# Fifteen tiles ahead of the edges, the last tiles mixed two turns behind, rank products in the middle of a turn, and first weights split by chunk

## The chip, the core and the metric

One core of one Trainium2 chip runs the whole kernel. The metric is the device time of one execution in microseconds (us); lower is better. The engines are TensorE (PE, with its weight loads PEld), VectorE (DVE), ScalarE (ACT), GpSimd (POOL) and SyncE (SP, which here only issues DMAs). Each has its own queue of instructions and works it off in order; semaphores tie the queues together.

## What is computed

A graph layer and a mixture-of-experts layer over 10,000 rows of 512 values, each with a residual. In the kernel the rows are 79 tiles of 128 rows.

```python
def _L0_gnn_ref(x, w1, w2, w3, b1, b2, b3, edge_row, edge_col, edge_val):
    support = x @ w1
    trans = x @ w2 + b2
    gate = jax.nn.sigmoid(x @ w3 + b3)
    msgs = support[edge_col] * edge_val[:, None]
    agg = jax.ops.segment_sum(msgs, edge_row, num_segments=n)
    out = jax.nn.relu(agg + b1)
    return trans + gate * (out - trans)
...
    gate_logits = jnp.einsum('bsd,de->bse', x, Wg)
    topv, topi = jax.lax.top_k(gate_logits, K)      # K = 2 of 8 experts
    w = jax.nn.softmax(topv, axis=-1)
    for e in range(n_experts):
        h = jax.nn.silu(jnp.einsum('bsd,df->bsf', x, W[e])) * jnp.einsum('bsd,df->bsf', x, V[e])
        y = y + gw[..., e:e + 1] * jnp.einsum('bsf,fd->bsd', h, W2[e])
...
x = x + _L0_gnn_ref(_layernorm(x, axis=-1), L0_gnn_w1, L0_gnn_w2, L0_gnn_w3, L0_gnn_b1, L0_gnn_b2, L0_gnn_b3, src, dst, edge_weight)
x = x + _L0_ffn_ref(_layernorm(x, axis=-1)[None], L0_ffn_Wg, L0_ffn_W, L0_ffn_V, L0_ffn_W2)[0]
```

There are 5,000 edges, padded to 40 tiles of 128.

## The kernel before

Every engine's program is written out by hand, so the order in which the loops are written is the order of each queue. Each float32 operand of a large product is split into a rounded high part and the rest (`_hi`, `_lo`), and a product of a tile is three matmuls for each of four chunks of 128 columns, 12 in all. A tile of rows needs two such products: the gate (`gate_product`, with w3) and the transform (`trans_product`, with w2). Each has a single bank of PSUM, which DVE reads into `gate_in` (L994) and `trans` (L1004).

The program has five stages.

1. **Start.** w3 and w2 are loaded, DVE sums their four chunks (L964, L966), PE turns the sum into a column mean (L1362), DVE subtracts it (`centred`, L972), ACT makes the high part (L762), and DVE the low part (L939). A weight is handled as one tensor of 128x2048. The mean of w2 comes ahead of all products in PE's queue.
2. **Tiles ahead of the edges.** The first `FIRST` = 9 tiles run through both products (`ahead` on DVE). With each, SP loads the tile after next (`load_tile`: 256 KB of rows and 256 KB of transposed rows), fills 1 MB of the accumulator `agg` in memory with b1 (`fill`, L420, 20 fills in all), and stores 512 KB of results (`store_lead`, L433: the gate, and a base, which DVE reads back in stage 4). The fills that are left, 8 of them, follow after the ninth tile.
3. **Edges.** 40 tiles of edges, with 20 more tiles of rows among them, one product behind each edge tile. POOL gathers source rows (L548) and adds the messages into `agg` (L588), one after another, and its queue waits for all fills ahead of the first (L634). With the third edge tile SP writes 4.4 MB of blank slots (L471). The tiles up to here, `LEADS` = `FIRST` + 20 = 29, are the leads.
4. **Turns.** The other 50 tiles have a turn each. Turn i computes tile LEADS + i, and it mixes (the sum with `agg`, ReLU and gate) the tile computed in the turn before, and in 29 of the turns also a lead, so that all 79 tiles are mixed. A mix is DVE's (L1166 for a lead, L1170 and L1174 for others), then POOL's addition into the ring `x1` of `X1_RING` = 6 buffers (L656), SP's store of it (L493), ACT's squares, PE's transposes (L1348) and logits (L1418). Four mixes make a group: DVE finds each row's class of experts (`classes`, L1206 last), POOL counts members (L677), PE ranks them (`ranks`, L1428, L1429, L1431), DVE makes slot numbers (`slots_of`), and POOL writes four tiles of slots (L689, `put_slots`). `ranks(g)` stands at the end of the turn, two turns after the group was closed. Turns 2 to 18 also prepare the experts' weights. After the last tile come four short turns without products.
5. **Pages.** The rows sorted by class are 106 pages, each through the experts. Ahead of it POOL blanks `page_meta` and ten page buffers (L711 to L715), gathers the table (L721) and then the first pages.

## Time and profile before

| | us |
|---|---|
| median of 3 runs | 1314.19 (1313.08 to 1316.95) |
| the profiled execution, its own time | 1312.21 |
| its span (first to last instruction) | 1310.5 |
| PE busy | 1148.1 (88%) |
| DVE busy | 968.3 (74%) |
| POOL busy | 828.0 (63%) |
| stages 1 and 2 end (gate of tile 8 read) | 81.4 |
| stage 3 ends (gate of tile 28 read) | 373.7 |
| stage 4: gate of tile 29 to gate of tile 78 | 390.9 to 833.1 |
| stage 5 begins with the gather of the table | 865.9 |

A stage is best read by the times at which DVE reads the gate product of a tile (L994), since there is one for each tile. The shares of busy time are means over stages with different limits: stage 5 makes up a third of the span and is the same in both kernels.

### The profile page before, as it was taken

To read this page: it belongs to the slowest core of one execution; us is meant where nothing else is said; L and a number is where in the kernel's file an instruction comes from. 1 tells how busy PE (TensorE), PEld (TensorE's weight loads), DVE (VectorE), ACT (ScalarE), POOL (GpSimd) and SP (SyncE) were. 2 spreads that over 40 slices of the span, in tenths; PEclk is the share of its full clock that TensorE was granted. 3 is DMA by queue.
4 is the path that set the end of the run, shared out by engine and by line. 5 is a ranking of instruction groups with operands and counts; after the bars stand their busy time and mean duration, and the time that the engine had idled before them with its cause. 6 is when DMAs were issued, how large, how long until landed. Compare 5 with 4: busy or idle time off the path is not lost. (4 is left out here: it accounts for less than half of the span.)

```text
span 1310.5 us, 23588 instructions
## 1 busy us (share of the span) xinstructions
PE 1148.1 (88%) x6486; PEld 974.3 (74%) x6486; DVE 968.3 (74%) x2293; ACT 550.6 (42%) x1421; POOL 828.0 (63%) x1013
## 2 busy tenths in 40 slices
PE   5887799999979899799998999819999999999997
PEld 3676678777767777687787877718888888888885
DVE  5573788888838987977877877616777777777776
ACT  2332333333325655555555655403334333343342
POOL 3752776777655787777788788853555555455553
PEclk9888899999999999899998988859999999999998
DMA  9999667676667756755666565112333333333200
GB/s 312 347 375 335 142 155 178 148 175 158 144 140 252 224 183 193 205 163 193 190 177 216 183 203 184 67 40 88 114 119 121 118 120 121 117 119 117 76 20 2
DMA packets 106812, 213.97 MB, mean 163 GB/s; under 512 B 19394, under 2 KB 24514, under 8 KB 106688
## 3 DMA queue, kind: packets, MB, share of 16 engines
q1 hardware_dynamic: 77792, 149.66, 35.5%
q0 software_dynamic: 28896, 62.79, 18.6%
q8 instruction: 61, 1.00, 0.3%
q14 instruction: 63, 0.52, 0.1%
HBM read 126.65 MB, written 99.91 MB: 173 GB/s over the span
## 5 line engine op out<-in xcount | busy, mean ns | idle before, releaser
L1343 PE MATMUL bank<-w_hi,xT_hi 128*128 128x512 f32 x632 | 268.9, 425 | 17.6 <-DVE gate_in L994 11.9
L1343 PE MATMUL bank<-w_lo,xT_hi 128*128 128x512 f32 x632 | 258.1, 408 | 0.0
L1343 PE MATMUL bank<-w_hi,xT_lo 128*128 128x512 f32 x632 | 257.9, 408 | 0.0
L744 POOL DMA_INDIRECT out_rows<-page_out,row_of x106 | 107.5, 1014 | 182.1 <-DVE page_out L1321 163.7
L1496 PE MATMUL bank<-wV_parts,pageT_hi 128*128 x848 | 212.7, 341 | 1.9 <-DVE pageT_lo L939 1.8
L1498 PE MATMUL bank<-wV_parts,pageT_lo 128*128 x848 | 189.5, 223 | 0.0
L1498 PEld LDWEIGHTS bank<-wV_parts,pageT_lo 128*128 128x128 f32 x848 | 164.2, 194 | 0.0
L1496 PEld LDWEIGHTS bank<-wV_parts,pageT_hi 128*128 128x128 f32 x848 | 161.5, 190 | 2.7 <-issue 2.7
L1343 PEld LDWEIGHTS bank<-w_hi,xT_hi 128*128 128x128 f32 x632 | 125.9, 199 | 46.8 <-DVE gate_in L994 13.5
L1343 PEld LDWEIGHTS bank<-w_hi,xT_lo 128*128 128x128 f32 x632 | 125.6, 199 | 29.0
L1343 PEld LDWEIGHTS bank<-w_lo,xT_hi 128*128 128x128 f32 x632 | 126.1, 200 | 24.4 <-issue 0.5
L732 POOL DMA_INDIRECT page_x<-x_rows,row_of x106 | 108.6, 1024 | 42.1 <-issue 33.3
L588 POOL DMA_INDIRECT agg<-messages_out,target x40 | 65.8, 1644 | 86.5 <-DVE target L1103 39.7
L689 POOL DMA_INDIRECT slots<-meta,slot_i x79 | 89.5, 1133 | 35.4 <-issue 17.8
L939 DVE TENSOR_TENSOR xT_lo<-xT_in,xT_hi 128x512 fp32r<-128x512 f32 x79 | 79.9, 1012 | 34.4 <-ACT xT_hi L768 34.1
L915 ACT ACTIVATE sig<-z,tables 128x128 f32<-128x128 f32 x106 | 42.6, 402 | 143.6 <-DVE z L1294 143.6
L939 DVE TENSOR_TENSOR hT<-bank,hT 64x256 fp32r<-64x256 f32 x106 | 45.3, 428 | 77.9 <-ACT hT L921 77.9
L542 POOL TENSOR_TENSOR a_rs<-a_ve,minus_half 128x1 f32<-128x1 f32 x79 | 56.8, 719 | 65.0 <-ACT a_ve L774 41.9
L1514 PE MATMUL bank<-wO_hi,hT 128*128 x212 | 94.4, 445 | 0.0
L908 ACT ACTIVATE z_low<-bank 128x256 f32<-128x256 f32 x106 | 40.8, 385 | 110.7 <-PE bank L1498 110.7
L1418 PEld LDWEIGHTS bank<-wg_c,x1T 128*128 128x128 f32 x632 | 80.1, 196 | 7.4 <-ACT x1T L859 3.5
L1514 PE MATMUL bank<-wO_lo,hT 128*128 x212 | 84.0, 396 | 0.0
(182 smaller groups left out, 2811.9 us busy)
## 6 DMA issues: line engine op xcount, KB each, us to landing
agg<-b_all SPq DMA_DIRECT2D x20, 1024.0 KB, 6.3
xT_in<-in_xT SPq DMA_DIRECT2D x79, 256.0 KB, 3.2
x_in<-in_x SPq DMA_DIRECT2D x79, 256.0 KB, 3.0
agg_in<-agg SPq DMA_DIRECT2D x79, 256.0 KB, 4.4
x_rows<-x SPq DMA_DIRECT2D x79, 256.0 KB, 6.2
...
slots<-page_meta SPq DMA_DIRECT2D x1, 4480.0 KB, 25.4
```

Source lines behind the costliest of these rows:

```text
L542: nc.gpsimd.tensor_tensor(a_rs[t % 2][:, :], a_ve[t % 2][:, :], minus_half[:, 0:1], ALU.pow).then_inc(a_rstd, 1)
L588: pool.indirect_dma_start(out=agg, out_offset=bass.IndirectOffsetOnAxis(ap=target[:, k:k + 1], axis=0), in_=edge_msg[k % EDGE_SLOTS], in_o ...
L689: pool.indirect_dma_start(out=slots, out_offset=bass.IndirectOffsetOnAxis(ap=slot_i[:, q, j:j + 1], axis=0), in_=meta[:, q, j, :], in_offs ...
L732: pool.indirect_dma_start(out=page_x[s % PAGE_RING][:, :], out_offset=None, in_=x1_rows, in_offset=bass.IndirectOffsetOnAxis(ap=row_of[:, ...
L744: pool.indirect_dma_start(out=out, out_offset=bass.IndirectOffsetOnAxis(ap=row_of[:, s:s + 1], axis=0), in_=page_out[s % 3][:, :], in_offs ...
L915: nc.scalar.activation(sig[s % 2][:, :, :], z[s % 2][:, :, 0:FE], ACT.Sigmoid, scale=tables[:, 1, s:s + 1]).then_inc(sig_rdy, 1)
L939: nc.vector.tensor_tensor(out, whole, f32(high), ALU.subtract).then_inc(done, 1)
L1343: last = nc.tensor.matmul(ps, a[:, c, :], b[:, c, :], start=n == 0, stop=n == len(terms) - 1)
L1418: last = nc.tensor.matmul(p_lg[b % 2][:, 0:NE], x1T[b % 2][:, c, :], wg_c[:, c, :], start=c == 0, stop=c == C - 1)
L1496: nc.tensor.matmul(out_hi_lo, hi[:, c, :], weights[:, bass.ds(pair[e] * 2 * P, 2 * P)], start=c == 0, stop=False)
L1498: done = nc.tensor.matmul(out_hi_lo[:, 0:P], lo[:, c, :], weights[:, bass.ds(pair[e] * 2 * P, P)], start=False, stop=c == C - 1)
L1514: done = nc.tensor.matmul(p_y[s % 2][:, :], hT[s % 2][:, e, :], wOp[b][:, bass.ds(pair[e], 1), :].rearrange("p a d -> p (a d)"), start=n = ...
```

## The change

- `FIRST` is 15 instead of 9. Six tiles move from the turns to stage 2; LEADS becomes 35, and 44 turns are left for the same 79 mixes.
- A tile computed in a turn is mixed two turns later instead of one, and `trans` has three buffers for that; the last turn mixes two tiles. `X1_RING` falls from 6 to 5.
- `ranks(g)` moves from the end of the turn (two turns after the group closed) to between gate product and transposes of the turn after (three turns behind).
- w3 and w2 are centred and split in chunks of 128x512, and the products of tile 0 wait for one chunk each. Their means go to other banks. The later weights are handled as before.
- The blanking for the pages moves from the end of POOL's turns to DVE: `page_meta` and seven buffers in turn 20, the other three after the turns.

Core of the diff:

```diff
-FIRST = 9
-X1_RING = 6
+FIRST = 15
+X1_RING = 5
+EARLY_PAGES = 7
...
-        if i > 0:
+        if i > 1:
+            now.append(LEADS + i - 2)
+        if i == TURNS:
             now.append(LEADS + i - 1)
...
-            pool.wait_ge(w_lo, WOB + 1)
-            nc.gpsimd.memset(page_meta[:, :], 0.0).then_inc(blank_rdy, 1)
-            for i in range(PAGE_RING):
-                nc.gpsimd.memset(page_x[i][:, :], 0.0).then_inc(blank_rdy, 1)
-            pool.wait_ge(blank_rdy, 3)
...
+            def chunks_hi(w):
+                for c in range(C):
+                    act_e.wait_ge(chunk_centred, C * w + c + 1)
+                    nc.scalar.activation(w_parts[w][0][:, c, :], stage[STAGED[w]][:, c, :], ACT.Copy).then_inc(chunk_hi, 1)
...
+            def chunks_split(w):
+                dve.wait_ge(w_mean, CENTRED.index(w) + 1)
+                chunk_centre(w, 0)
+                for c in range(1, C):
+                    chunk_centre(w, c)
+                    chunk_low(w, c - 1)
+                chunk_low(w, C - 1)
...
             def trans_bias(t):
                 dve.wait_ge(trans_ps, t + 1)
-                if t - 2 < LEADS:
-                    after(dve, kept, t - 1)
+                if t - 3 < LEADS:
+                    after(dve, kept, t - 2)
                 else:
-                    dve.wait_ge(base_rdy, t - 1)
-                    dve.wait_ge(diff_rdy, t - 1 - LEADS)
+                    dve.wait_ge(base_rdy, t - 2)
+                    dve.wait_ge(diff_rdy, t - 2 - LEADS)
...
-            centred(W3)
+            xT_low(0)
+            chunks_split(W3)
+            chunks_added(W2)
             a_moments_of(0)
-            chunks_added(W2)
-            weight_lo(W3)
-            xT_low(0)
-            centred(W2)
+            chunks_split(W2)
             a_moments_of(1)
-            weight_lo(W2)
...
-            ahead(6)
+            for t in range(6, FIRST - 2):
+                ahead(t)
...
+                if i == BLANK_IN:
+                    wait_parts(dve, WOB)
+                    nc.vector.memset(page_meta[:, :], 0.0).then_inc(blank_rdy, 1)
+                    for p in range(EARLY_PAGES):
+                        nc.vector.memset(page_x[p][:, :], 0.0).then_inc(blank_rdy, 1)
...
                 if t < TILES:
                     gate_product(t)
+                for g in closed_in(i - 3):
+                    ranks(g)
                 for b in mixed_in(i - 1):
                     x1_transpose(b)
                 if t < TILES:
                     trans_product(t)
                 for b in mixed_in(i - 1):
                     logits(b)
-                for g in closed_in(i - 2):
-                    ranks(g)
```

The order of instructions at the places that matter. PE's queue at its beginning, before; `messages_out` holds the sum of the chunks, `w` is w3, and the wait `w_lo` is for all of it:

```order
L1362 MATMUL bank<-messages_out,one_over_D 128x512 [waits w_sum,memset_done]
L1362 MATMUL bank<-messages_out,one_over_D 128x512 [waits w_sum]
L1343 MATMUL bank<-w_hi,xT_hi 128x512 [waits xT_lo,w_lo]
L1343 MATMUL bank<-w_lo,xT_hi 128x512
L1343 MATMUL bank<-w_hi,xT_lo 128x512
```

and now:

```order
L1399 MATMUL bank<-messages_out,one_over_D 128x512 [waits w_sum,memset_done]
L1399 MATMUL bank<-messages_out,one_over_D 128x512 [waits w_sum]
L1410 MATMUL bank<-w_hi,xT_hi 128x512 [waits chunk_lo,xT_lo]
L1410 MATMUL bank<-w_lo,xT_hi 128x512
L1410 MATMUL bank<-w_hi,xT_lo 128x512
L1410 MATMUL bank<-w_hi,xT_hi 128x512 [waits chunk_lo]
```

The first product waits chunk by chunk, and both means stay ahead of it. DVE's queue at the same place, before:

```order
3 L972 TENSOR_TENSOR stage0<-stage0,bank0 128x2048 [waits w_mean]
4 L980 BN_STATS a_st<-x_in0 128x6 [waits x_ld0]
5 L983 BN_AGGR a_mv0<-a_st 128x2 [waits a_stats]
6 L964 TENSOR_TENSOR messages_out<-stage1 128x1024 [waits stage_ld1]
7 L966 TENSOR_TENSOR messages_out<-messages_out 128x512 [waits w_pairs]
8 L939 TENSOR_TENSOR w3_lo<-stage0,w3_hi 128x2048 [waits w_hi]
```

and now, with `stage0` holding w3 and `stage1` holding w2:

```order
4 L989 TENSOR_TENSOR stage0<-stage0,bank2 128x512 [waits w_mean]
5 L989 TENSOR_TENSOR stage0<-stage0,bank2 128x512
6 L951 TENSOR_TENSOR w3_lo<-stage0,w3_hi 128x512 [waits chunk_hi]
7 L989 TENSOR_TENSOR stage0<-stage0,bank2 128x512
8 L951 TENSOR_TENSOR w3_lo<-stage0,w3_hi 128x512 [waits chunk_hi]
9 L989 TENSOR_TENSOR stage0<-stage0,bank2 128x512
10 L951 TENSOR_TENSOR w3_lo<-stage0,w3_hi 128x512 [waits chunk_hi] x2
11 L976 TENSOR_TENSOR messages_out<-stage1 128x1024 [waits stage_ld1]
```

The sum of w2, on which the second mean waits, now stands behind all of w3's split. Last, PE's queue around the ranks of a group in a turn, before:

```order
L1418 MATMUL bank<-wg_c,x1T 128x8 [waits lg_sb,x1T_sb]
L1418 MATMUL bank<-wg_c,x1T 128x8 x3
L1428 MATMUL bank<-member,behind_r 128x112 [waits member_rdy,slot_rdy]
L1429 MATMUL bank<-slot,ones 128x112
L1431 MATMUL bank<-earlier_of,ones 128x112 [waits counted]
L1343 MATMUL bank<-w_hi,xT_hi 128x512 [waits xT_lo,gate_sb]
```

and now:

```order
L1380 MATMUL bank<-w_hi,xT_lo 128x512
L1470 MATMUL bank<-member,behind_r 128x112 [waits member_rdy,slot_rdy]
L1471 MATMUL bank<-slot,ones 128x112
L1473 MATMUL bank<-earlier_of,ones 128x112 [waits counted]
L1385 MATMUL bank<-ident,x_1 128x128 [waits x1T_sb,x1_rdy]
```

The three rank matmuls stand a turn later, behind a gate product, and the waits `member_rdy` (DVE) and `counted` (POOL) ask for work of the turn before.

## Rows read from the trace of the kernel before

**Rows 1.** Windows: stretch and length, then busy us (instructions) of each engine, granted clock, DMA share, GB/s.

```profile
60.00:80.00 20.00, 20.00 (x88) 16.36 (x88) 15.05 (x33) 6.19 (x14) 14.06 (x15) 0.97 0.97 359
...
565.00:830.00 265.00, 249.18 (x1347) 212.33 (x1347) 210.99 (x528) 151.59 (x456) 215.52 (x240) 0.95 0.60 188
```

**Rows 2.** Timeline of DVE: start, length; the gates of tiles 7, 8, 12, 28, 29, 78.

```profile
74.72 0.74 DVE L994 SCALAR_TENSOR_TENSOR gate_in<-bank,a_rs,b_all 128x512 f32<-128x512 f32 x1
...
81.40 0.74 DVE L994 SCALAR_TENSOR_TENSOR gate_in<-bank,a_rs,b_all 128x512 f32<-128x512 f32 x1
...
160.03 0.75 DVE L994 SCALAR_TENSOR_TENSOR gate_in<-bank,a_rs,b_all 128x512 f32<-128x512 f32 x1
...
373.69 0.75 DVE L994 SCALAR_TENSOR_TENSOR gate_in<-bank,a_rs,b_all 128x512 f32<-128x512 f32 x1 [2.67 <-PE bank L1343]
...
390.94 0.75 DVE L994 SCALAR_TENSOR_TENSOR gate_in<-bank,a_rs,b_all 128x512 f32<-128x512 f32 x1
...
833.13 0.74 DVE L994 SCALAR_TENSOR_TENSOR gate_in<-bank,a_rs,b_all 128x512 f32<-128x512 f32 x1
```

**Rows 3.** Timeline of PE in turns: where gate products or ranks begin.

```profile
612.54 0.49 PE L1343 MATMUL bank<-w_hi,xT_hi 128*128 128x512 f32 x1
...
619.43 0.49 PE L1343 MATMUL bank<-w_hi,xT_hi 128*128 128x512 f32 x1
...
627.62 0.30 PE L1428 MATMUL bank<-member,behind_r 128*128 128x112 f32 x1
```

**Rows 4.** Waits from 398 to 830 us: us in total, times, longest.

```profile
PE bank L1431 <- POOL earlier_of L677: 21.4, 17, 5.0
...
PE bank L1428 <- DVE member L1206: 10.6, 6, 3.3
```

**Rows 5.** DMA issues: count, KB each, median us from issue to landing.

```profile
agg<-b_all SPq DMA_DIRECT2D x20, 1024.0 KB, 6.3
...
x_rows<-x SPq DMA_DIRECT2D x79, 256.0 KB, 6.2
...
slots<-page_meta SPq DMA_DIRECT2D x1, 4480.0 KB, 25.4
...
slots<-meta,slot_i POOLq DMA_INDIRECT x79, 4.8
```

**Rows 6.** Waits from 88 to 160 us, where the edges begin.

```profile
POOL agg L588 <- DMA agg<-messages_out,target: 20.5, 3, 8.4
POOL edge_x L548 <- issue: 17.6, 7, 16.6
```

**Rows 7.** Groups of POOL, 565 to 830 us: busy us, mean ns, idle before.

```profile
L689 POOL DMA_INDIRECT slots<-meta,slot_i x48 | 54.4, 1133 | 22.3 <-DVE slot_i L1228 11.1 <-issue 10.8 <-ACT a_ve L774 0.3
L565 POOL TENSOR_TENSOR base_gate<-trans,x_in 128x512 f32<-128x512 f32 x31 | 44.3, 1429 | 0.0
L656 POOL TENSOR_TENSOR x<-x,base_gate 128x512 f32<-128x512 f32 x30 | 42.1, 1402 | 3.3 <-DVE x L1174 1.9
...
L542 POOL TENSOR_TENSOR a_rs<-a_ve,minus_half 128x1 f32<-128x1 f32 x30 | 19.5, 650 | 13.0 <-DVE trans L1004 6.5 <-ACT a_ve L774 6.2
```

**Rows 8.** Timeline of POOL at the end of the turns.

```profile
858.35 0.96 POOL L689 DMA_INDIRECT slots<-meta,slot_i  x1 [0.31 <-issue]
...
859.77 4.74 POOL L713 MEMSET page_x<- 128x512 f32 x10
...
865.91 1.69 POOL L721 DMA_INDIRECT page_meta<-slots,page_i  x1 [1.14 <-issue]
```

**Rows 9.** Timeline of DVE: the second half of a mix, beside POOL's L565 and without it.

```profile
605.01 1.58 DVE L1174 TENSOR_TENSOR x<-x,base_gate 128x512 f32<-128x512 f32 x1
...
613.09 0.69 DVE L1174 TENSOR_TENSOR x<-x,base_gate 128x512 f32<-128x512 f32 x1
```

**Rows 10.** Timeline of DVE and PE in the start.

```profile
11.02 2.29 DVE L972 TENSOR_TENSOR stage<-stage,bank 128x2048 f32<-128x2048 f32 x1 [2.23 <-PE bank L1362]
...
28.15 0.39 PE L1343 MATMUL bank<-w_hi,xT_hi 128*128 128x512 f32 x1
```

More of the change, by code:

```diff
@@ L182, in gnn_experts_kernel @@
         gate_in = [sb(f"gate_in{i}", [P, D], F32, dense) for i in range(2)]
-        trans = [sb(f"trans{i}", [P, D], F32, dense) for i in range(2)]
+        trans = [sb(f"trans{i}", [P, D], F32, dense) for i in range(3)]
         keep = [sb(f"keep{i}", [P, D], F32, dense) for i in range(2)]
@@ L250, in gnn_experts_kernel @@
         w_centred = sem("w_centred")
+        chunk_centred = sem("chunk_centred")
+        chunk_hi = sem("chunk_hi")
+        chunk_lo = sem("chunk_lo")
         w_hi = sem("w_hi")
@@ L371, in loads_of, with wait_parts @@
             return sum(2 if v in (WOA, WOB) else C for v in range(w + 1) if STAGED[v] == STAGED[w])
+        def wait_parts(eng, w):
+            if w in (W3, W2):
+                eng.wait_ge(chunk_lo, C * (w + 1))
+            else:
+                eng.wait_ge(w_lo, w - W1 + 1)
         ADD_IN, MEAN_IN, CENTRE_IN = {2: WVA, 10: WVB}, {3: WVA, 11: WVB}, {4: WVA, 12: WVB}
@@ L376, in gnn_experts_kernel @@
         LOAD_IN = {0: WVA, 6: WVB, 12: WOA, 15: WOB}
+        BLANK_IN = 20
         LAST_TURN = TURNS + 4
-        assert TURNS > 20
+        assert TURNS > BLANK_IN
         def f32(a):
@@ L564, in base_of @@
                     freed(pool, t - 4)
-                    nc.gpsimd.tensor_tensor(base_gate[t % 4][:, 0, :], trans[t % 2][:, :], x_in[t % 4][:, :],
+                    nc.gpsimd.tensor_tensor(base_gate[t % 4][:, 0, :], trans[t % 3][:, :], x_in[t % 4][:, :],
                                             ALU.add).then_inc(base_rdy, 1)
@@ L569, in base_of @@
                 pool.wait_ge(trans_sb, t + 1)
-                nc.gpsimd.tensor_tensor(keep[t % 2][:, :], keep[t % 2][:, :], trans[t % 2][:, :],
+                nc.gpsimd.tensor_tensor(keep[t % 2][:, :], keep[t % 2][:, :], trans[t % 3][:, :],
                                         ALU.mult).then_inc(kept, 1)
@@ L790, in _ @@
             xT_high(0)
-            weight_hi(W3)
+            chunks_hi(W3)
             a_variance(0)
-            weight_hi(W2)
+            chunks_hi(W2)
             a_variance(1)
@@ L950, in weight_lo @@
                     return
-                low_part(lo[:, :, :], stage[STAGED[w]][:, :, :], hi[:, :, :], w_hi, w + 1, w_lo)
+                low_part(lo[:, :, :], stage[STAGED[w]][:, :, :], hi[:, :, :], w_hi, w - W1 + 1, w_lo)
             def pair_sum(w):
@@ L970, in centred @@
                 dve.wait_ge(w_mean, i + 1)
-                mean = (p_gate, p_trans, p_mean, p_mean)[i]
+                mean = p_mean
                 nc.vector.tensor_tensor(stage[STAGED[w]][:, :, :], stage[STAGED[w]][:, :, :],
@@ L974, in centred, with chunk_centre, chunk_low @@
                                         ALU.subtract).then_inc(w_centred, 1)
+            def chunk_centre(w, c):
+                nc.vector.tensor_tensor(stage[STAGED[w]][:, c, :], stage[STAGED[w]][:, c, :], p_sumT[w][:, :],
+                                        ALU.subtract).then_inc(chunk_centred, 1)
+            def chunk_low(w, c):
+                hi, lo = w_parts[w]
+                low_part(lo[:, c, :], stage[STAGED[w]][:, c, :], hi[:, c, :], chunk_hi, C * w + c + 1, chunk_lo)
+            def chunks_split(w):
[5 more added lines that the diff above has]
+                chunk_low(w, C - 1)
             def a_moments_of(t):
@@ L1169, in mix @@
                 dve.wait_ge(trans_sb, u + 1)
-                nc.vector.scalar_tensor_tensor(x1[b % X1_RING][:, :], agg_in[b % 3][:, :], 0.0, trans[u % 2][:, :],
+                nc.vector.scalar_tensor_tensor(x1[b % X1_RING][:, :], agg_in[b % 3][:, :], 0.0, trans[u % 3][:, :],
                                                ALU.max, ALU.subtract).then_inc(diff_rdy, 1)
@@ L1251, in _ @@
                     trans_bias(t)
+                if i == BLANK_IN:
[3 more added lines that the diff above has]
+                        nc.vector.memset(page_x[p][:, :], 0.0).then_inc(blank_rdy, 1)
+                    dve.wait_ge(blank_rdy, 3)
+                    nc.vector.memset(page_meta[:, :].rearrange("p (s f) -> p s f", f=META)[:, :, 0:1],
+                                     float(NOWHERE)).then_inc(blank_rdy, 1)
+            for p in range(EARLY_PAGES, PAGE_RING):
+                nc.vector.memset(page_x[p][:, :], 0.0).then_inc(blank_rdy, 1)
             dve.wait_ge(class_ps, 1)
@@ L1364, in _ @@
             pe.wait_ge(memset_done, 8)
-            column_means(W3, p_gate, edge_chunk)
-            column_means(W2, p_trans, edge_chunk)
-            pe.wait_ge(w_lo, W3 + 1)
-            gate_product(0)
-            pe.wait_ge(w_lo, W2 + 1)
-            trans_product(0)
+            column_means(W3, p_sumT[W3], edge_chunk)
+            column_means(W2, p_sumT[W2], edge_chunk)
+            pe.wait_ge(xT_lo, 1)
+            for w, ps, done in ((W3, p_gate, gate_ps), (W2, p_trans, trans_ps)):
+                for c in range(C):
+                    pe.wait_ge(chunk_lo, C * w + c + 1)
+                    for n, (a, b) in enumerate(((0, 0), (0, 1), (1, 0))):
+                        last = nc.tensor.matmul(ps[:, :], xTp[0][a][:, c, :], w_parts[w][b][:, c, :],
+                                                start=c + n == 0, stop=c + n == C + 1)
+                last.then_inc(done, 1)
             for t in range(1, FIRST):
@@ L1399, in _ @@
             sums(0)
-            pe.wait_ge(w_lo, W1 + 1)
+            wait_parts(pe, W1)
             for k in range(EDGE_TILES):
@@ L1448, in _ @@
                     logits(b)
-                for g in closed_in(i - 2):
-                    ranks(g)
                 if i in MEAN_IN:
                     w = MEAN_IN[i]
-                    after(pe, w_centred, CENTRED.index(w))
+                    after(pe, w_centred, CENTRED.index(w) - CENTRED.index(WVA))
                     column_means(w, p_mean, stage[1 - STAGED[w]][:, 2, :])
```

16 lines of the change are left out of this document (7 added, 9 removed).

## The prediction

> **What bounds the kernel now.** I read the windows first, then the times at which DVE reads each gate product, which cut the run into stages. In the window of 565 to 830 us PE is busy 249 of 265 us and DVE 211, POOL 215.5 [rows 1]. That stage, the turns, is one of PE, and stage 2 is one of PE and of the DMA engines together: in 60 to 80 us PE has no gap at all, and the DMA engines are busy 97% at 359 GB/s [rows 1].
>
> The gates give the stages [rows 2]. From tile 28 back to tile 12 the edges run at (373.69 - 160.03) / 16 = 13.35 us a tile. The four tiles before them, 8 to 12, took 78.6 us, where four such steps are 53.4, so the beginning of the edges loses 25.2 us. The turns take 833.13 - 390.94 = 442.2 us from gate to gate for 49 turns, 9.02 each.
>
> What PE has to do in a turn can be read from three starts [rows 3]. A turn with one mix took 619.43 - 612.54 = 6.89 us, the next, with two mixes, 627.62 - 619.43 = 8.19. So a mix costs PE 1.30 us and the two products of a tile 5.59. The 49 turns carry 78 mixes and 19 groups of ranks, for whose three small matmuls I take 0.6 us: 49 x 5.59 + 78 x 1.30 + 19 x 0.6 = 386.7 us. The measured time is 55.5 us more. Of that, 32.0 us are waits at the rank matmuls, 21.4 for POOL's counts and 10.6 for DVE's classes [rows 4]. Some of the remaining 23.5 is their echo: the granted clock of that window is 0.95 and not 1 [rows 1].
>
> **The six tiles in stage 2: +35.0 us.** A tile there moves 1 MB of fill [rows 5] and, by the kernel, 0.5 MB of loads and 0.5 MB of store, in all 2.10 MB. At 359 GB/s [rows 1] that is 5.84 us, and PE needs 5.59, so the DMA engines set 6 x 5.84 = 35.0. The ends are 5.59 a tile (33.5) and the last tile's 81.40 - 74.72 = 6.68 [rows 2] (40.1). Their keep and base on POOL and sigmoids on ACT hide beside the products.
>
> **The beginning of the edges: -17 us.** At the first edges POOL stood still for 16.6 us [rows 6]; the cause is its wait for all 20 fills, since eight of them were queued after tile 8. Now 18 are issued with the tiles and two are left, some 6 us of traffic, while POOL comes to that wait later by all of the six tiles. So this stall should go. The other stall stays. The blank slots take 25.4 us to land [rows 5], and in their shadow POOL waits 20.5 us for its additions into `agg` [rows 6]; part of that is hidden, since POOL otherwise runs ahead of DVE. Of the 25.2 us lost I leave 8. The ends are -8 (half of the first stall was hidden anyway) and -25.
>
> The remaining steps of the edges, and the passage to the turns (gate 28 to gate 29, 17.2 us), have the same work and stay.
>
> **The turns: -60 us.** There are 43 intervals instead of 49, with 77 mixes, so 1.79 in a turn and not 1.59. PE: 43 x 5.59 + 77 x 1.30 + 19 x 0.6 = 351.9, or 8.18 a turn. The rank waits of 32.0 us should go, for each asks for work of the turn before and PE has a gate product ahead of it. The third `trans` buffer and the mix two turns behind only cover waits that the rows hardly show, and bring nothing by themselves.
>
> But then POOL is late next. In 30 turns of the window it was busy 215.5 us and spent 10.8 on issue gaps [rows 1, 7]. A tile costs it 1.43 + 0.65 = 2.08 [rows 7]; the rest, 226.3 - 62.4 = 163.9 us over 47 mixes, is 3.49 a mix. Now that is 2.08 + 1.79 x 3.49 = 8.33 a turn, above PE's 8.18. DVE comes to about 7.5 (7.03 a turn now and 0.2 of a mix more). POOL also waited 11.1 + 1.9 + 6.5 + 6.2 us for DVE and ACT in those 30 turns [rows 7], 0.86 a turn. Of this I keep 0.5, as a turn's mixes still begin on DVE. That makes 8.85 a turn and 43 x 8.85 = 380.6. The ends are 8.2, PE's own work, and 9.6, POOL with all of its present idle time.
>
> DVE gets nine memsets in turn 20. The trace has none on DVE; POOL's take 4.74 / 10 = 0.47 us [rows 8], and a two-operand operation of 128x512 takes 0.69 [rows 9], so 4.3 to 6.2 us. DVE has 1.3 us free in a turn and PE a product of slack, so I charge 1.5 (0 to 6). The turns are 382.1 us, a saving of 60.1.
>
> `X1_RING` of 5 adds a wait that the rows don't have: the second mix of a turn needs the store of the first mix two turns back. SP issues that about 1.6 us after the next turn's first mix begins, and it takes 6.2 us to land [rows 5]; the mix comes 9.5 us after that beginning. There are 1.7 us to spare, so it costs nothing unless landing goes above 7.9. Behind it on DVE would stand the low part and the gate read, and PE behind those.
>
> **The end of the turns: +1 us.** The memsets of POOL ended at 864.5 and the gather started at 865.91 [rows 8]. Without them the last slot write is next: issued at 858.35, with 4.8 us to land [rows 5, 8], it gives 863.2, so only 2.7 of some 6 us are won. Against this, the last turn mixes two tiles and closes a group right behind that of turn 43, so that POOL has 5.4 us of slots in front of the last group's counts. I take +3.7, which leaves +1 (-3 to +5).
>
> **The start: 0.** The split by chunks doesn't let PE begin early, because the mean of w2 stays ahead of the products and its sum now comes after all of w3's split. From 11.02 us [rows 10] DVE has eight operations (5.2 us at 0.65), the sum (1.9), PE the mean (2.1), so tile 0's gate begins near 20.3 and not at 18.9. The chunks of w2 are then ready at PE's pace, and its second product ends near 28.1; tile 1 began at 28.15 [rows 10]. I take 0, from -1.5 to +1.5.
>
> One row speaks on the price of the smaller pieces: 2.29 us for 128x2048 [rows 10] and 0.69 for 128x512 [rows 9], so four pieces cost 0.47 us more than one. The Trainium skill, in VectorE: DVE Perf Modes, section on the TRN2 errata, says that each instruction pays a fixed extra and gives (N+151)/0.96 ns for a float32 tensor_tensor. The trace agrees with both lengths. By that rule the sixteen pieces cost 1.9 us of DVE more, which would make the start +1.9 if nothing hid it.
>
> **The sum.** 35.0 - 17 - 60.1 + 1 + 0 = -41.1. The profiled execution took 1312.21 us, so 1271.1; the median of the runs is 2.0 above it, so 1273. Stage 5 has the same instructions and keeps its time.
>
> **Rivals.**
>
> *PE sets the pace.* POOL's operations shorten where DVE doesn't disturb them, and a turn takes 8.45: the turns are 364.9, and the time 1256. For it speaks that PE is at 94% now, against it POOL's 8.33.
>
> *The beginning of the edges stays slow.* The six tiles run at 6.68 and the ramp gains only 8: 14 us more, 1287. For it speaks the DMA share of 97%, which the six tiles prolong.
>
> *POOL keeps all its idle time.* It is idle (265 - 226.3) / 30 = 1.29 us a turn now, so 8.33 + 1.29 = 9.62 a turn, 415.2 us, and 1306. The change then does for PE what it says, and the waits only change their name. A mix slows beside POOL: 1.58 us with POOL's addition running, 0.69 without [rows 9]. The Trainium skill states the same in its GPSIMD Engine Reference, section Key points: POOL shares its SBUF interfaces with VectorE, in contention with instructions of two SBUF inputs. The trace agrees, and this raises the chance of this case a little.
>
> *Slower: POOL's peaks don't average out.* A turn with two mixes and slots is on POOL 2 x 1.40 + 4 x (1.13 + 0.3) + 2.08 and 1.7 of group statistics = 12.3 us, since `put_slots` of one group and the statistics of the next fall in one turn where groups close two turns apart. If each such turn lasts that long and the other 24 take 8.18, the turns are 19 x 12.3 + 24 x 8.18 = 430, with the memsets 431.5, and the time is 1323. It is slower from 9.81 us a turn on. Against it speaks that PE waits nowhere for POOL's `x1` in the present turns, with the same peaks.
>
> **Chances.** Forecast (8.6 to 9.2 us a turn) 0.52, PE sets the pace 0.14, slow beginning 0.11, POOL idle as before 0.13, peaks 0.10. The range is 1250 to 1308: it leaves out the peaks and the outer parts of the first and the fourth. A measurement can tell about 0.3% (4 us) from no change. Faster by more 0.85, within it 0.06, slower 0.09.
>
> **What will show it.** Stage 2 ends (gate of tile 14) near 116.4; gate 34 near 392 and gate 35 near 409; gate 78 near 791. POOL's gather that waits for the fills waits under 3 us. PE's waits at the ranks fall from 32 us below 8. In the turns POOL's share rises above 90%. If gate 18 comes more than 62 us after gate 14, the second step is wrong; if the 43 turns take over 400 us, the third is, and the waits of PE name the engine.

## The result and the profile after

The changed kernel takes 1297.63 us (median; 1294.75 to 1299.22) where the kernel before takes 1314.54 (1313.08 to 1316.95) beside it. The ratio is 0.9867 [0.9844, 0.9890]: faster by 17 us, where 41 were forecast. The profiled execution took 1297.87 us, 14.3 less than that of before.

The gates, read as in [rows 2], are now these. Gate reads of DVE in the profile after (start, duration, engine, line):

```profile
27.58 0.74 DVE L1022 SCALAR_TENSOR_TENSOR gate_in<-bank,a_rs,b_all 128x512 f32<-128x512 f32 x1
...
113.93 0.74 DVE L1022 SCALAR_TENSOR_TENSOR gate_in<-bank,a_rs,b_all 128x512 f32<-128x512 f32 x1
...
393.03 0.75 DVE L1022 SCALAR_TENSOR_TENSOR gate_in<-bank,a_rs,b_all 128x512 f32<-128x512 f32 x1 [2.68 <-PE bank L1380]
...
409.93 0.74 DVE L1022 SCALAR_TENSOR_TENSOR gate_in<-bank,a_rs,b_all 128x512 f32<-128x512 f32 x1
...
816.30 0.74 DVE L1022 SCALAR_TENSOR_TENSOR gate_in<-bank,a_rs,b_all 128x512 f32<-128x512 f32 x1
```

They are tiles 0, 14, 34, 35 and 78. Cut at the same places, the two profiled executions compare so:

| stage | before | after | difference | forecast |
|---|---|---|---|---|
| to the last gate of stage 2 (tile 8; 14) | 81.4 | 113.9 | +32.5 | +35.0 |
| 20 tiles of the edges (to gate 28; 34) | 292.3 | 279.1 | -13.2 | -17 |
| passage (to gate 29; 35) | 17.2 | 16.9 | -0.3 | 0 |
| turns (to gate 78): 49; 43 | 442.2 | 406.4 | -35.8 | -60.1 |
| from gate 78 to the end | 477.4 | 479.8 | +2.4 | +1 |

So the miss lies in the turns, 24.3 us of it. The windows of the turns, first of before, then of after, there below one of stage 2 (columns: time, busy time and instructions of PE, weight loads, DVE, ACT and POOL, granted clock, DMA share, GB/s):

```profile
390.90:833.10 442.20, 405.37 (x2120) 342.65 (x2121) 358.09 (x836) 246.78 (x721) 341.20 (x368) 0.93 0.63 195
```

```profile
76.00:114.00 38.00, 38.00 (x171) 31.49 (x169) 26.50 (x50) 11.97 (x27) 26.26 (x26) 1.00 1.02 384
...
409.90:816.30 406.40, 372.64 (x1964) 314.93 (x1965) 357.51 (x791) 234.08 (x688) 319.18 (x349) 0.93 0.67 209
```

The second row of after is the one that matters. PE is idle 406.4 - 372.6 = 33.8 us (36.8 before), and its granted clock is 0.93 as before. A clock of 0.93 on average means that for part of the time it is at the lower of its two levels, 1.2 GHz. If PE's work had run at 2.4 GHz throughout, about 372.6 x 0.07 = 26 us would be gone; the clock during PE's idle time costs nothing. So a turn splits into three parts. They come from the same view in windows of 2 us: what the clock took is PE's busy time x (1 - clock), summed over the windows, and PE's own work is what is left (one execution each, rounded):

| turns | us | PE idle | mean clock | lost to the clock | PE's own work | per turn |
|---|---|---|---|---|---|---|
| before, 49 | 442.2 | 36.8 | 0.93 | 26.3 | 379.1 | 9.02 |
| after, 43 | 406.4 | 33.7 | 0.93 | 26.1 | 346.5 | 9.45 |

PE's own work fell by 32.6 us. The two other columns, 63.1 us before, were meant to shrink to about half; they are 59.8. PE's waits there, in the list of waits of before:

```profile
PE bank L1431 <- POOL earlier_of L677: 21.4, 17, 5.0
PE bank L1428 <- DVE member L1206: 10.6, 6, 3.3
PE bank L1343 <- DVE gate_in L994: 9.7, 2, 7.2
PE bank L1418 <- ACT x1T L859: 1.1, 1, 1.1
```

and in that of after:

```profile
PE bank L1380 <- DVE gate_in L1022: 17.6, 9, 6.9
PE bank L1473 <- POOL earlier_of L691: 13.9, 7, 3.2
PE bank L1380 <- DVE trans L1032: 3.3, 4, 1.5
PE bank L1460 <- ACT x1T L871: 2.9, 4, 1.1
PE bank L1470 <- DVE member L1233: 2.0, 2, 1.1
```

The gate waits of 7.2 and 6.9 us stand at the passage into the turns in both, for the most part ahead of the window, so the list adds up to more than PE's idle time in it. The rank waits (L1431 and L1428, now L1473 and L1470) fell from 32.0 to 15.9 us; the others rose from 10.8 to 23.8. PE waits for DVE's gate read nine times, where it had twice: a gate product can't begin while DVE has not read the one before out of the bank.

DVE itself is slower. It was busy 358.1 us in 49 turns, 7.31 a turn, and is busy 357.5 in 43, 8.31 a turn. The same operations last longer, first before, then after (busy time, mean ns, idle time before):

```profile
L939 DVE TENSOR_TENSOR xT_lo<-xT_in,xT_hi 128x512 fp32r<-128x512 f32 x49 | 50.9, 1039 | 31.8 <-ACT xT_hi L768 31.6
L1166 DVE SCALAR_TENSOR_TENSOR x<-agg_in,lead_in 128x512 f32<-128x512 f32 x29 | 20.9, 722 | 1.5 <-DMA lead_in<-lead_rows 1.5
```

```profile
L951 DVE TENSOR_TENSOR xT_lo<-xT_in,xT_hi 128x512 fp32r<-128x512 f32 x43 | 57.9, 1347 | 32.7 <-ACT xT_hi L780 32.6
L1193 DVE SCALAR_TENSOR_TENSOR x<-agg_in,lead_in 128x512 f32<-128x512 f32 x35 | 32.5, 928 | 0.8 <-DMA lead_in<-lead_rows 0.8
```

The time that DVE's operations take beyond the shortest of their kind adds up to 64 us in the turns before, 1.3 a turn, and to 88 after, 2.0 a turn.

What a wait does beyond its own length can be seen at one of them. PE in the profile after, the first matmuls of each line from 661.8 us on, idle time in brackets:

```profile
661.80 0.46 PE L1473 MATMUL bank<-earlier_of,ones 128*128 128x112 f32 x1 [2.26 <-POOL earlier_of L691]
662.06 1.94 PE L1385 MATMUL bank<-ident,x 128*128 128x128 f32 x8
663.65 0.78 PE L1380 MATMUL bank<-w_hi,xT_hi 128*128 128x512 f32 x1
664.23 0.63 PE L1380 MATMUL bank<-w_lo,xT_hi 128*128 128x512 f32 x1
664.65 0.55 PE L1380 MATMUL bank<-w_hi,xT_lo 128*128 128x512 f32 x1
665.04 0.40 PE L1380 MATMUL bank<-w_hi,xT_hi 128*128 128x512 f32 x1
```

and the windows of 2 us around it:

```profile
658.00:660.00 2.00, 1.54 (x8) 1.15 (x7) 2.00 (x2) 1.55 (x4) 2.00 (x3) 1.00 0.96 294
660.00:662.00 2.00, 0.20 (x1) 0.20 (x1) 1.22 (x2) 1.78 (x7) 1.76 (x4) 0.89 0.78 197
662.00:664.00 2.00, 2.00 (x10) 2.00 (x11) 0.96 (x1) 1.60 (x8) 1.69 (x3) 0.50 0.89 328
664.00:666.00 2.00, 2.00 (x9) 1.57 (x8) 1.86 (x5) 1.14 (x3) 2.00 (x3) 0.76 0.44 122
666.00:668.00 2.00, 2.00 (x15) 1.79 (x13) 1.97 (x5) 1.78 (x7) 1.69 (x2) 1.00 0.85 286
```

PE stands 2.26 us for POOL's counts, the clock goes to its lower level (0.50), and the eight transposes behind it span 1.94 us where they span 1.03 to 1.07 in most turns. From 662 to 666 us PE loses 2 x 0.50 + 2 x 0.24 = 1.5 us to the clock. The wait of 2.26 us came to 3.7 in all, if the fall of the clock is put down to it.

The start came out as forecast in sum: tile 0's gate is read 1.8 us later (27.58 for 25.75), and by the end of stage 2 nothing of it is left (tile 8's gate with the new start and nine tiles ahead, in `e1_first9` below: 81.61 for 81.40). POOL's gather that waited for the fills no longer does: its longest wait for an issue in 110 to 200 us is 2.0 us, where it was 16.6 [rows 6]. The end, POOL in the profile after:

```profile
848.70 0.96 POOL L703 DMA_INDIRECT slots<-meta,slot_i  x1 [0.30 <-issue]
852.29 1.67 POOL L728 DMA_INDIRECT page_meta<-slots,page_i  x1 [2.64 <-issue]
```

From the last slot write to the gather it is 3.6 us and was 7.6 [rows 8], so 4.0 are won where I said 2.7. But the last slot write comes 848.70 - 816.30 = 32.4 us behind gate 78, and came 858.35 - 833.13 = 25.2 behind it: 7.2 lost where I said 3.7.

### The profile page after: what moved, and what is told of

Its sections match the earlier page's. It is cut to its first block and busy times, and to the rows that moved or that the text cites. A ratio compares the mean times of both kernels' runs of the same rounds, so it can differ in the third digit from the quotient of the medians.

```text
span 1296.1 us, 23629 instructions
## 1 busy us (share of the span) xinstructions
PE 1147.3 (89%) x6486; PEld 974.5 (75%) x6486; DVE 992.5 (77%) x2311; ACT 553.9 (43%) x1433; POOL 823.7 (64%) x1007
## 3 DMA queue, kind: packets, MB, share of 16 engines
q0 software_dynamic: 28896, 62.79, 19.1%
## 5 line engine op out<-in xcount | busy, mean ns | idle before, releaser
L1380 PE MATMUL bank<-w_hi,xT_hi 128*128 128x512 f32 x624 | 262.3, 420 | 28.2 <-DVE gate_in L1022 20.2
L1380 PE MATMUL bank<-w_lo,xT_hi 128*128 128x512 f32 x624 | 252.9, 405 | 0.0
L1380 PE MATMUL bank<-w_hi,xT_lo 128*128 128x512 f32 x624 | 252.6, 405 | 0.0
L1380 PEld LDWEIGHTS bank<-w_hi,xT_hi 128*128 128x128 f32 x624 | 123.0, 197 | 57.2 <-DVE gate_in L1022 23.2
L1380 PEld LDWEIGHTS bank<-w_hi,xT_lo 128*128 128x128 f32 x624 | 122.9, 197 | 28.0
L1380 PEld LDWEIGHTS bank<-w_lo,xT_hi 128*128 128x128 f32 x624 | 122.9, 197 | 23.8 <-issue 0.2
L951 DVE TENSOR_TENSOR xT_lo<-xT_in,xT_hi 128x512 fp32r<-128x512 f32 x79 | 86.0, 1088 | 39.8 <-ACT xT_hi L780 39.3
L951 DVE TENSOR_TENSOR hT<-bank,hT 64x256 fp32r<-64x256 f32 x106 | 45.3, 427 | 77.9 <-ACT hT L933 77.9
L795 ACT ACTIVATE base_gate<-gate_in 128x512 f32<-128x512 f32 x79 | 49.7, 629 | 124.3 <-DVE gate_in L1022 124.2
L703 POOL DMA_INDIRECT slots<-meta,slot_i x79 | 84.2, 1066 | 29.1 <-issue 17.4
```

The lines of the kernel that those rows point to most:

```text
L703: pool.indirect_dma_start(out=slots, out_offset=bass.IndirectOffsetOnAxis(ap=slot_i[:, q, j:j + 1], axis=0), in_=meta[:, q, j, :], in_offs ...
L951: nc.vector.tensor_tensor(out, whole, f32(high), ALU.subtract).then_inc(done, 1)
L1380: last = nc.tensor.matmul(ps, a[:, c, :], b[:, c, :], start=n == 0, stop=n == len(terms) - 1)
```

## The experiments

Twelve kernels, in three groups, each beside runs of the kernel before on the same chip (medians 1311.83, 1311.05 and 1311.82 us). All ratios are to the kernel before; the changed kernel has 0.9867. Stages are from one profiled execution each; executions of one kernel lie up to 10 us apart, so a stage's difference of a few us alone shows little. The theories named in the expectations were formed after the result.

### Is it the six tiles, the ranks, or the mixing

**Six tiles back.** `e1_first9`, the changed kernel with

```diff
-FIRST = 15
+FIRST = 9
```

> The changed kernel with FIRST back at 9 (50 turns, 29 leads), all else as changed. Theory D (DVE bounds the turns, its operations lengthened beside POOL's): the 49 turns take some 8.9 us each, 436 in place of 442, and the time is 1308 (1303 to 1314), so that most of the gain of the whole change is FIRST's. Rival R (the ranks' waits were the gain, and FIRST=15 spoils it by crowding the mixes): turns of 8.4 us, 412, and a time of 1284 to 1295, below the changed kernel's 1297.6.

Measured: 1295.61 us (1290.77 to 1298.13), 0.987 [0.9833, 0.9907]. The turns are 421.6 us, 8.60 each, neither the 8.9 of theory D (1308 us in all) nor the 8.4 of rival R, whose time of at most 1295 it just misses. So with the new order the six tiles net nothing: they cost 32.3 us ahead of the edges, gain 17.3 in the edges, and only 15.2 in the turns. PE's own work did fall, by 33 us, but its idle time is 5 us and its loss to the clock 13 us higher with FIRST = 15. The window of the 49 turns shows the clock at 0.97:

```profile
394.50:816.10 421.60, 393.33 (x2097) 331.76 (x2097) 370.98 (x841) 242.26 (x707) 337.01 (x364) 0.97 0.66 202
```

**Ranks back.** `e2_ranks_back`, the changed kernel with

```diff
-                for g in closed_in(i - 3):
-                    ranks(g)
                 for b in mixed_in(i - 1):
                     x1_transpose(b)
...
                     logits(b)
+                for g in closed_in(i - 2):
+                    ranks(g)
```

> The changed kernel with the ranks again at the end of the turn, two turns behind. Theory D: PE waits at the ranks as before (over 30 us of waits in the turns), but most of it is wait it would have had anyway for DVE's gate read, so the time rises by 3 to 12 us, to 1301 to 1310. Rival R: it rises by the 16 us that the ranks' waits fell and their clock, 18 to 30 us, to 1316 or more.

Measured: 1312.54 us, 1.0004 [0.9983, 1.0025]. The turns are 424.2 us. Theory D had at most 1310, rival R at least 1316: it lies between them. The move of the ranks is worth 15 us by the medians and 18 by the ratios; without it the change gains nothing. In the window PE is idle 47.0 us and its clock 0.90:

```profile
409.20:833.40 424.20, 377.17 (x1955) 318.17 (x1956) 359.85 (x792) 235.94 (x692) 322.67 (x351) 0.90 0.65 202
```

That is 13 us more of idle time than after, and 6 more lost to the clock, with 2 less of own work.

**Old mixing and rings.** `e3_old_rings`, the changed kernel with the mix one turn behind, two `trans` buffers and `X1_RING = 6`:

```diff
-        if i > 1:
-            now.append(LEADS + i - 2)
-        if i == TURNS:
+        if i > 0:
             now.append(LEADS + i - 1)
...
-X1_RING = 5
+X1_RING = 6
...
-trans[t % 3]
+trans[t % 2]
```

> The changed kernel with mixing one turn behind, two trans buffers and six x1 buffers as before. Theory D: nothing waited for these rings, so the same time within 3 us (1295 to 1301). Rival S (the fifth x1 buffer or the extra mix in the last turn costs time): 1285 to 1292.

Measured: 1285.65 us (1284.67 to 1287.12), 0.9806 [0.9777, 0.9834], 12 us better than the change as it is, 8 by the ratios, as rival S had it. The tail is 472.1 us (479.8), the turns 402.5 (406.4), the clock 0.95. So this part of the change costs time.

**Six tiles alone.** `e4_before_first15`, the kernel before with `FIRST = 15` and the tiles ahead of it:

```diff
-FIRST = 9
+FIRST = 15
...
-            ahead(6)
+            for t in range(6, FIRST - 2):
+                ahead(t)
```

> The kernel before with FIRST = 15 alone. Theory D: stage 2 and the beginning of the edges give +32.5 and -13, and 43 turns of about 9.9 us with the ranks' waits take 426, 16 less: 1314.5 + 19 - 16 = 1317 (1308 to 1322); so alone it gains nothing. Rival F (the gain is FIRST's): 1300 or less.

Measured: 1305.35 us, 0.9945 [0.9925, 0.9966]; turns 423.1, 9.84 each. It is 7 us faster than before, where theory D expected 1317 us and rival F 1300 or less: neither. The edges gain 15.8 us here as well (276.5). Gate 14 stands at 114.57 (113.93 after): without the split by chunks stage 2 takes the same, so the chunks bring nothing that shows, as forecast.

### Which engine makes PE wait

**Half of POOL's sums.** `e5_pool_half`: POOL's two additions of a tile and a mix work on 256 of 512 columns, so half of these sums is left out.

```diff
-nc.gpsimd.tensor_tensor(x1[b % X1_RING][:, :], x1[b % X1_RING][:, :], rest, ALU.add).then_inc(x1_rdy, 1)
+nc.gpsimd.tensor_tensor(x1[b % X1_RING][:, 0:256], x1[b % X1_RING][:, 0:256], rest[:, 0:256], ALU.add).then_inc(x1_rdy, 1)
```

(and the same for `base_gate`)

> The changed kernel; POOL's two additions of a turn (the base of a tile, and the second half of each mix) work on 256 of 512 columns, so half of each sum is left out. POOL has 1.7 us less in a turn. Theory P (POOL bounds the turns: per tile 1.8 us and per mix 4.3 fit the two settings of FIRST, which is close to its 2.08 and 3.49): the 43 turns fall from 406 to 365 or less, and the time to 1256 or less. Theory D (DVE bounds, POOL only lengthens it): 375 to 390, time 1266 to 1281, with DVE's first half of a lead's mix back to 0.7 us from 1.04. Rival E (PE and its clock bound): 400 or more.

Measured: 1253.28 us, 0.9556 [0.9522, 0.9590]. The turns are 365.1 us, 8.49 each. The window:

```profile
412.70:777.80 365.10, 353.06 (x1953) 301.06 (x1954) 304.78 (x791) 234.96 (x692) 255.41 (x352) 0.97 0.74 235
```

PE is idle 12.0 us and the clock is 0.97. These are, within 0.1 us, the numbers that theory P asked for. PE's instructions were not touched; its own work is 343 us (365.1 - 12.0 - 10.0), 3 less. The other 38 of the 41 us came out of the idle time (22) and the clock (16). POOL was busy 319 of 406 us (79%), and still its work lay, directly or through DVE, behind two thirds of what PE waited for.

Directly PE waited only 13.9 us for POOL's counts in the profile after, and 17.6 for DVE's gate read. DVE shows the way through. Its groups in 535 to 750 us, in the profile after (busy time, mean ns):

```profile
L951 DVE TENSOR_TENSOR xT_lo<-xT_in,xT_hi 128x512 fp32r<-128x512 f32 x23 | 28.5, 1240 | 13.4 <-ACT xT_hi L780 13.4
L1201 DVE TENSOR_TENSOR x<-x,base_gate 128x512 f32<-128x512 f32 x22 | 19.7, 897 | 2.3
L1022 DVE SCALAR_TENSOR_TENSOR gate_in<-bank,a_rs,b_all 128x512 f32<-128x512 f32 x23 | 17.1, 742 | 0.2 <-PE bank L1380 0.2
L1193 DVE SCALAR_TENSOR_TENSOR x<-agg_in,lead_in 128x512 f32<-128x512 f32 x17 | 16.3, 956 | 0.0
L1242 DVE SCALAR_TENSOR_TENSOR half_gap<-lo_first,gap_n 128x4 f32<-128x4 f32 x10 | 6.0, 597 | 0.9
```

and with half of POOL's sums:

```profile
L951 DVE TENSOR_TENSOR xT_lo<-xT_in,xT_hi 128x512 fp32r<-128x512 f32 x25 | 22.9, 915 | 13.6 <-ACT xT_hi L780 13.4
L1201 DVE TENSOR_TENSOR x<-x,base_gate 128x512 f32<-128x512 f32 x25 | 19.4, 776 | 2.6
L1022 DVE SCALAR_TENSOR_TENSOR gate_in<-bank,a_rs,b_all 128x512 f32<-128x512 f32 x25 | 18.6, 744 | 3.5 <-PE bank L1380 3.4
L1193 DVE SCALAR_TENSOR_TENSOR x<-agg_in,lead_in 128x512 f32<-128x512 f32 x20 | 13.6, 682 | 0.0
L1242 DVE SCALAR_TENSOR_TENSOR half_gap<-lo_first,gap_n 128x4 f32<-128x4 f32 x12 | 3.9, 323 | 1.1
```

The same DVE operations are 325, 121 and 274 ns shorter (L951, L1201, L1193), and the small one of 128x4 is nearly halved. The last is chance in part: its mean is 280 ns in the turns of `e8_blank_pool`, with POOL's sums whole. The gate read, of which one input comes from PE's bank, is alike in both, 742 and 744 ns. The Trainium skill, GPSIMD Engine Reference, section Key points, states contention for instructions of VectorE with two SBUF inputs; the trace agrees on which of them stretch and which doesn't.

The trace shows more than a slowing. Two places in the profile after, DVE and POOL:

```profile
510.29 4.76 DVE L951 TENSOR_TENSOR xT_lo<-xT_in,xT_hi 128x512 fp32r<-128x512 f32 x1
...
513.25 1.25 POOL L670 TENSOR_TENSOR x<-x,base_gate 128x512 f32<-128x512 f32 x1
...
693.25 2.58 DVE L1242 SCALAR_TENSOR_TENSOR half_gap<-lo_first,gap_n 128x4 f32<-128x4 f32 x1
...
693.27 1.27 POOL L579 TENSOR_TENSOR base_gate<-trans,x_in 128x512 f32<-128x512 f32 x1
694.51 1.28 POOL L670 TENSOR_TENSOR x<-x,base_gate 128x512 f32<-128x512 f32 x1
```

The operation of 128x4 takes 0.16 us elsewhere; here it ends at 695.83, 0.04 us after the second of POOL's two additions. The low part of 4.76 us ends 0.55 us after POOL's last. So it is for every operation of a tile's low part or a mix in the turns that lasts over 0.85 us: all 43 end 0.55 us (within 0.01) after a POOL addition does. All others last 0.68 to 0.77. DVE's operation stands until POOL's additions are through; additions that follow each other directly hold it for all of them.

Halving POOL's sums therefore took work from two engines: POOL was busy 64 us less in the turns, and DVE, with the same instructions, 53 us less (357.5 to 304.8; the time beyond the shortest falls from 88 to 33). The run shows that POOL's additions cost PE its time. It doesn't tell POOL's own lateness from DVE's being held.

**Half of two DVE operations.** `e6_dve_half` leaves out, in the turns, half of the low part of a tile's transposed input and half of the mix's second multiplication, both on DVE.

```diff
-                    low_part(lo[:, :, :], xT_in[t % 2][:, :, :], hi[:, :, :], xT_hi, t + 1, xT_lo)
+                    n = C if t <= LEADS else C // 2
+                    low_part(lo[:, 0:n, :], xT_in[t % 2][:, 0:n, :], hi[:, 0:n, :], xT_hi, t + 1, xT_lo)
...
-nc.vector.tensor_tensor(x1[b % X1_RING][:, :], x1[b % X1_RING][:, :], base_gate[u % 4][:, 1, :],
+nc.vector.tensor_tensor(x1[b % X1_RING][:, 0:256], x1[b % X1_RING][:, 0:256], base_gate[u % 4][:, 1, 0:256],
```

> The changed kernel; in the turns DVE's low part of a tile works on two chunks of four, and the second multiplication of a mix on 256 columns, so half of each is left out. DVE has at least 0.6 us less in a turn. Theory D: the 43 turns fall by 26 us or more, to 380, and the time to 1272. Theory P: they fall by less than 8 us, time 1290 to 1298. Rival E: no change.

Measured: 1282.59 us, 0.9779 [0.9736, 0.9823]. The window:

```profile
405.74:798.73 392.99, 360.99 (x1953) 306.07 (x1954) 331.61 (x792) 233.02 (x688) 307.14 (x349) 0.96 0.69 217
```

The turns fall by 13 us to 393.0, between what the two theories asked for. DVE is busy 26 us less and POOL 12 less. PE is still idle 32.0 us, and 11 of the 13 us are clock (26.1 to 15.4). A us taken from DVE's busy time gave 0.5 us of turns. At that rate, an estimate, the 53 us that DVE lost in `e5_pool_half` make up 27 of its 41 us, so theory D is not out. This run does not tell how much is DVE's own work and how much that POOL is disturbed less.

**ScalarE's order.** `e7_act_order`: in the changed kernel ScalarE makes the x1 moments of the turn before, and doesn't stand at POOL's newest sum ahead of the next tile.

```diff
-                for b in mixed_in(i):
+                for b in mixed_in(i - 1):
                     b_moments_of(b)
```

> The changed kernel; ACT takes the sums and squares of a mix one turn later, so its queue never stands at POOL's x1 of the same turn (45.1 us of waits) with the next tile's high part behind it. If that chain (POOL's x1, ACT, the high part, DVE's low part, 22.5 us of waits) sets the pace: the turns fall by 15 to 22 us and the time to 1275 to 1283. If it only is slack: 1294 to 1301; the statistics of a group come later, so 3 us more are possible.

Measured: 1292.45 us, 0.9854 [0.9825, 0.9884]; the turns 402.0 us, 4.4 less. The time lies between the two expectations, the interval overlaps that of the changed kernel, and PE's idle time is not less (36.1 us), so an effect is not shown.

**Blanking back on POOL.** `e8_blank_pool` moves the memsets of the pages back behind POOL's turns.

```diff
+            wait_parts(pool, WOB)
+            nc.gpsimd.memset(page_meta[:, :], 0.0).then_inc(blank_rdy, 1)
+            for i in range(PAGE_RING):
+                nc.gpsimd.memset(page_x[i][:, :], 0.0).then_inc(blank_rdy, 1)
```

> The changed kernel with the blanking of the page buffers back on POOL behind the turns. Both theories: what follows the last gate grows by 3 to 6 us, and turn 20 gets shorter by up to 5, so 1295 to 1302. If the memsets on DVE cost more in the turns than they win at the end: below 1295.

Measured: 1300.49 us, 0.9919 [0.9893, 0.9944]. The tail is 484.1 us, 4.3 more; the turns 407.3, so the nine memsets in DVE's turn 20 cost nothing that shows.

### How the parts go together

**Mixing alone.** `e9_mix_one`: as `e3_old_rings` in its first hunk only; the ring of five and three `trans` buffers stay.

> The changed kernel with its mixing one turn behind its tile again, as before the change; X1_RING 5 and the three trans buffers stay. It splits the 12 us that the mixing and the buffers together gave back (1285.65 us against 1297.6). Theory M, the later mixing itself is what costs: it makes the last two mixes and their logits come later, and keeps a tile's buffers of the base and of trans in use a turn longer: the tail falls from 479.8 to about 472 us, the turns from 406.4 to about 402, 1286 us in all. Theory B, the smaller ring of x1 costs: with five buffers the mixing waits for one, and the time stays at 1294 us or over although the tail falls.

Measured: 1283.53 us (1280.39 to 1287.77), 0.9801 [0.9766, 0.9836]; turns 397.8, tail 474.0. Theory M holds: the later mixing is what costs, 14 us by the medians and 9 by the ratios, and the smaller ring nothing that shows.

**FIRST with the old mixing.** `e10_old_first9` and `e11_old_first12` are `e3_old_rings` with

```diff
-FIRST = 15
+FIRST = 9
```

and with 12.

> The changed kernel with the mixing one turn behind, two trans buffers and X1_RING 6 (1285.65 us with FIRST = 15), and FIRST = 9 as before the change. Six tiles go back from the time ahead of the edges into the turns. Theory N, the moved tiles bring nothing, since the turns go by POOL and VectorE and by their number of mixes: the turns grow by some 15 us (402.5 to 417), the edges by 18 (277.4 to 295), and the time ahead of the edges shrinks by 33 (115.4 to 82): 1285 us, within 4 us of FIRST = 15. Theory T, the tiles are worth something once the mixing isn't late: with PE's floor of 8.2 us a turn the turns grow by 25 us or more, and the time is 1293 us or over.

> As the run with the old mixing and rings, with FIRST = 12: three of the six tiles ahead of the edges. Theory N: 1285 us, within 3 us of both its neighbours. A rival, that the gain at the beginning of the edges (agg and edge_x of POOL queued behind tiles) is had with the first few tiles and the cost is linear: the edges then lose their 13 to 17 us with three tiles already, for 16 us ahead of the edges, and the time is 1277 us or under.

Measured: 1299.98 us, 0.9917 [0.9895, 0.9938], and 1296.92 us, 0.9898 [0.9865, 0.9931]. I expected no effect, and theory T was right: with the mixing one turn behind, six tiles out of the turns bring 433.1 - 402.5 = 30.6 us there, and 14 in all. Three of them bring 15.3 in the turns; they bring most of the gain of the edges too (295.0 to 282.2 us, and 277.4 with six), but cost 18.0 us ahead of them and 3.6 at the end, so neither number of the second expectation came out.

Side by side, the price of the six tiles in the turns depends on the mixing:

| turns, FIRST 9 to 15 | us | PE's own work | PE idle | clock |
|---|---|---|---|---|
| mixing one turn behind, ranks moved | -30.6 | -34.4 | +4.7 | -0.8 |
| mixing two turns behind, ranks moved | -15.2 | -33.4 | +5.5 | +12.6 |
| kernel before (one behind, ranks not moved) | -19.1 | -33.5 | +8.1 | +6.3 |

Own work is alike in all three. Between the first two the idle time is alike too, and the granted clock makes the difference. The third, from the kernel before and `e4_before_first15`, shows that the place of the ranks matters as well. Why two turns behind the clock is low for longer with 43 turns, and not with 49, no run shows.

**Best version.** `e12_old_act` is `e3_old_rings` with ScalarE's order of `e7_act_order`.

> As the run with the old mixing and rings (1285.65 us), and ScalarE writes a tile's x1 moments of the turn before instead of those just being mixed, so that it does not stand waiting for POOL's sum ahead of the next tile's xT_high. With the mixing two turns behind this gave 4.4 us in the turns and 5 in all. Theory A, PE's waits for the transposed tile behind ScalarE are a separate loss: again about 4 us, 1281 us. Theory P, POOL and VectorE set the pace and PE only waits elsewhere: the turns stay within 2 us of 402.5, and the time within 3 us of 1285.6.

Measured: 1281.61 us, 0.9748 [0.9695, 0.9802]. One of its four executions took 2432 us, which nothing here explains; the ratio is without it. The turns are 396.0 us, 6.5 less than in `e3_old_rings`, which leans to theory A but doesn't show it, as the intervals of the two overlap. It is the fastest of the kernels that leave nothing out, with `e9_mix_one` inside its interval.

Over these profiles, more idle time and more loss to the clock mostly go together. The turns of each:

| kernel | turns, us | PE idle | lost to the clock |
|---|---|---|---|
| half of POOL's sums | 365.1 | 12.0 | 10.0 |
| FIRST 9 | 421.6 | 28.2 | 13.5 |
| old mixing, FIRST 9 | 433.1 | 31.2 | 17.3 |
| best version | 396.0 | 31.7 | 14.9 |
| old mixing, FIRST 12 | 417.8 | 31.8 | 23.8 |
| half of two DVE operations | 393.0 | 32.0 | 15.4 |
| mixing one behind | 397.8 | 32.7 | 17.4 |
| after | 406.4 | 33.7 | 26.1 |
| old mixing and rings | 402.5 | 35.9 | 16.5 |
| ScalarE's order | 402.0 | 36.1 | 21.6 |
| blanking on POOL | 407.3 | 36.4 | 25.4 |
| before | 442.2 | 36.8 | 26.3 |
| before with FIRST 15 | 423.1 | 44.9 | 32.6 |
| ranks back | 424.2 | 47.1 | 32.5 |

A us of PE's waiting comes with 0.5 to 0.8 us lost to the clock. That is not a price: with 31 to 37 us of idle time the loss is anything from 15 to 26, so the sum of the waits alone does not set it. What does, no run here shows. The place at 661.8 us shows the order of events, a wait and then the lower clock.

## Why the prediction was off

**Stage 2, +35.0: near, with the wrong engine.** +32.5, or 5.4 us a tile, 1 us under the lower end of 33.5. I had let the DMA engines set the pace at 359 GB/s. They carried 384, and from 76 to 114 us PE has no gap at all at a clock of 1.00. PE's 5.59 a tile was too high too; I had read it in the turns, where the mean clock is 0.95.

**The beginning of the edges, -17: right in kind.** The stall of 16.6 us is gone, the wait for the blank slots stays (POOL waits 16.4 us for `agg`, 10.0 of it at once). -13.2 were measured, inside my range of -8 to -25; why 3.8 us less, no run shows.

**The start, 0, and the passage: right**, within 0.3 us each.

**The end, +1: the sum nearly, not its terms.** The blanking is worth 4 us and not 2.7, shown by `e8_blank_pool`. The last mixes and slots cost 7.2 and not 3.7, and `e9_mix_one` gets 5.8 of the tail back.

**The turns, -60: the step that failed.** They took 9.45 us each and not 8.85. I had built this number from POOL's own work of 8.33 us and 0.5 us of idle time. POOL's own work was put too high: its 319 us busy and 15 of issue gaps are 7.8 a turn, so PE's own 8.06 is larger (I had 8.18). DVE's was put too low: I had about 7.5 and it was busy 8.31, the most of all engines but PE, for the most part because its operations were held longer beside POOL's additions: 2.0 us a turn beyond their shortest, where it was 1.3. And what comes on top of PE's own work was mis-sized. I wrote that the rank waits should go; 15.9 of 32.0 us stayed, and PE's waits for DVE and ACT rose by 13.0, so that its idle time fell by 3 us only. I called part of the remaining 23.5 us the clock's "echo" but gave it no price; it was 26.3 us before and is 26.1 now, nearly as large as the idle time. With the 0.78 of idle time and 0.61 of the clock that a turn has after, on PE's own 8.06, the sum comes out at 9.45. What makes the clock's part as large as it is stays open.

The clause that the third `trans` buffer and the mix two turns behind "bring nothing by themselves" was wrong in sign: the mix two turns behind costs 9 to 14 us with FIRST = 15 (`e9_mix_one`). I had looked for the waits that it covers, and not for when the mixes' results are wanted: at the end, where the last two mixes now come together (5.8 us of the tail). The other 8.6 us are in the turns, where they go with the clock (17.4 lost instead of 26.1) and not with PE's idle time (32.7 for 33.7).

**The rivals.** The one nearest to what happened is that POOL keeps its idle time and the waits only change their name: 9.62 a turn and 1306 us, against 9.45 and 1297.6. That its number is so near is partly luck: POOL's work is 7.8 a turn where it has 8.33, and POOL's idle time 1.7 where it has 1.29. Its mechanism stands better: POOL kept its idle time, the waits in part changed their name, and `e5_pool_half` shows that less of POOL's work, with the instructions of PE and DVE untouched, gives back two thirds of what PE waits (21.7 of 33.7 us). PE did not set the pace: the turns are 1.39 us longer than its own work. POOL's peaks did not make it slower, but closing turns are the long ones: of the 43 intervals between their gates, the 18 in which a group closes average 10.7 us, the other 25 average 8.5. Of what should show it, the fills' wait came true, gate 14 was 2.5 us off, gates 34 and 35 were 1 us off, gate 78 was 25 off, and POOL's share in the turns rose from 77% to 79% and not above 90%.
